# Layer norm of token tiles in pairs, four x buffers, quartered tables, folds placed singly

### What does this kernel compute?

```python
xn = layernorm(x)                         # per token, over 1024 channels
qkv = xn @ c_attn_w.T + c_attn_b          # 16 heads of 64
q_lat, k_lat, v_lat = q @ q2l_w.T, k @ kv2l_w.T, v @ kv2l_w.T   # to 32, with biases
q_lat, k_lat = rope(q_lat), rope(k_lat)
att = softmax(causal((q_lat @ wqk_w.T + b) @ k_lat.T / sqrt(32)))
s = ((att @ v_lat) @ l2o_w.T + b) @ cproj_w.T + cproj_b
h = silu(xn @ w_gate.T / 127) * (xn @ w_up.T / 127)             # 3072 hidden, int weights
out = x + s * silu(h @ w_down.T / 127)
```

### What does the change do?

The S entries become pairs of tiles: VectorE takes both tiles' statistics, ScalarE both roots, and then both are scaled. x and its normalised form have four buffers each instead of three; the raw weights have four instead of six. The first four tiles of x are loaded at once, and the load of tile t+4 follows the transpose of tile t. Each quarter of the tables is loaded after the third transpose of its chunk of four tiles, with a semaphore of its own. In `FIRST`, a "w" entry is now one fold instead of four, and folds stand between the items; `normalise` runs by another count of the clock. GpSimd waits for x once among the first weights instead of three times. The waits of TensorE and of the tables follow the four buffers.

```diff
 UNITS = [(0, 0), (0, 1), (1, 0), (1, 1), (0, 2), (1, 2), (2, 0), (2, 1), (2, 2),
          (0, 3), (1, 3), (2, 3), (3, 0), (3, 1), (3, 2), (3, 3)]
 EARLY_HT = 3
-FIRST = [("ff", 0), ("w", 0), ("q", 0),
-         ("ff", 1), ("q", 1), ("w", 1), ("q", 2), ("q", 3),
-         ("ff", 2), ("q", 4), ("q", 5), ("w", 2), ("q", 6), ("q", 7), ("q", 8),
-         ("ff", 3), ("q", 9), ("q", 10), ("q", 11), ("w", 3), ("q", 12), ("q", 13), ("q", 14),
-         ("w", 4), ("w", 5), ("q", 15)]
+FIRST = [("ff", 0), ("w", 0), ("w", 1), ("w", 2), ("w", 3), ("q", 0), ("w", 4),
+         ("ff", 1), ("w", 5), ("q", 1), ("w", 6), ("w", 7), ("q", 2), ("w", 8), ("q", 3), ("w", 9),
+         ("ff", 2), ("w", 10), ("q", 4), ("w", 11), ("q", 5), ("q", 6), ("w", 12), ("q", 7),
+         ("w", 13), ("q", 8), ("w", 14),
+         ("ff", 3), ("w", 15), ("q", 9), ("w", 16), ("q", 10), ("w", 17), ("q", 11), ("w", 18),
+         ("q", 12), ("w", 19), ("q", 13), ("w", 20), ("q", 14), ("w", 21), ("w", 22), ("w", 23),
+         ("q", 15)]
 
 FOLDS = [(kd, 2 * g + a) for g in range(4) for kd in range(2) for a in range(2)
          ] + [(2, p) for p in range(8)]
...
@@ -203,14 +205,14 @@
             emit(queue, size[queue[0][0]] - at[0])
 
 
-    tiles = list(range(NT))
+    pairs = list(range(NT // 2))
     clock = 0
 
-    def normalise(upto):
-        while tiles and tiles[0] < upto:
-            plan.append(("S", tiles.pop(0)))
-
-    normalise(6)
+    def normalise(tiles):
+        while pairs and 2 * pairs[0] < tiles:
+            plan.append(("S", pairs.pop(0)))
+
+    normalise(4)
     for what, a in FIRST:
         if what == "ff":
             normalise(4 * a + 4)
@@ -218,16 +220,15 @@
                 for kind in "GU":
                     emit([(kind, ht, a)], 8)
                     clock += 8
-                    normalise(6 + clock // 16)
+                    normalise(4 + (clock + 12) // 14)
         elif what == "w":
-            for n in range(4 * a, 4 * a + 4):
-                emit([("W", n)], 8)
-                clock += 2
+            emit([("W", a)], 8)
+            clock += 2
         else:
             normalise(4 * UNITS[a][1] + 4)
             plan.append(("Q", a))
             clock += 16
-            normalise(6 + clock // 16)
+            normalise(4 + (clock + 12) // 14)
             if a >= 1:
                 plan.append(("R", a - 1))
                 clock += 4
...
 NSLOT = 6
-NRAW = 6
+NRAW = 4
 
 W_DONE = [ITEM_NO[("BO", w[1])] if w[0] == "CF" else ITEM_NO[(w[0], w[1], 3)] for w in WEIGHTS]
...
 
-        xst = [early(1024, F32) for _ in range(3)]
-        xn = [early(1024, BF16) for _ in range(3)]
+        xst = [early(1024, F32) for _ in range(4)]
+        xn = [early(1024, BF16) for _ in range(4)]
         raw = [early(1024, BF16) for _ in range(NRAW)]
         wp = [early(4096, BF16) for _ in range(3)]
...
-        x_in = [sem("x_in%d" % b) for b in range(3)]
-        xnT_in = [sem("xnT_in%d" % b) for b in range(3)]
+        tab_in = [sem("tab_in%d" % b) for b in range(4)]
+        x_in = [sem("x_in%d" % b) for b in range(4)]
+        xnT_in = [sem("xnT_in%d" % b) for b in range(4)]
         raw_in = [sem("raw_in%d" % b) for b in range(NRAW)]
         w_in = [sem("w_in%d" % b) for b in range(NSLOT)]
...
@@ -442,22 +444,26 @@
             sy.dma_start(out=cf[:], in_=dram["cf"]).then_inc(cf_in, 16)
             sy.dma_start(out=ce, in_=dram["ce"]).then_inc(cf_in, 16)
 
-            def transpose(tt):
+            def load_x(tt):
+                sy.dma_start(out=xst[tt % 4], in_=dram["x"][tt * 128:(tt + 1) * 128, :]
+                             ).then_inc(x_in[tt % 4], 16)
+
+            for tt in range(4):
+                load_x(tt)
+            for tt in range(NT):
                 sy.wait_ge(nrm_s, tt + 1)
                 sy.dma_start_transpose(
                     out=xnT[:].rearrange("p (c t) -> p c t", c=NCT)[:, :, tt * 128:(tt + 1) * 128],
-                    in_=xn[tt % 3]).then_inc(xnT_in[tt % 3], 16)
-
-            for tt in range(NT):
-                if tt >= 3:
-                    transpose(tt - 3)
-                sy.dma_start(out=xst[tt % 3], in_=dram["x"][tt * 128:(tt + 1) * 128, :]
-                             ).then_inc(x_in[tt % 3], 16)
-                if tt == 2:
-                    sy.dma_start(out=cos_f, in_=dram["cos"]).then_inc(tab_in, 16)
-                    sy.dma_start(out=sins_f, in_=dram["sins"]).then_inc(tab_in, 16)
-            for tt in range(NT - 3, NT):
-                transpose(tt)
+                    in_=xn[tt % 4]).then_inc(xnT_in[tt % 4], 16)
+                if tt + 4 < NT:
+                    load_x(tt + 4)
+                if tt % 4 == 2:
+
+                    sl = slice(tt // 4 * 512, (tt // 4 + 1) * 512)
+                    sy.dma_start(out=cos_f[:, sl], in_=dram["cos"][:, sl]
+                                 ).then_inc(tab_in[tt // 4], 16)
+                    sy.dma_start(out=sins_f[:, sl], in_=dram["sins"][:, sl]
+                                 ).then_inc(tab_in[tt // 4], 16)
 
 
             k = ITEM_NO[("D", 7, 3)]
@@ -496,9 +502,9 @@
 
             for n in range(NSLOT):
                 weight(n)
-                if n % 2 == 1:
-
-                    po.wait_ge(x_in[n % 3], 16)
+                if n == 1:
+
+                    po.wait_ge(x_in[1], 16)
             for n in range(NRAW):
                 po.wait_ge(nrm_s, n + 1)
                 raw_tile(n)
...
@@ -751,19 +757,22 @@
             ve.wait_ge(set_v, 3)
             ve.memset(mp[:], 0.0).then_inc(set_v, 1)
 
-            def stats(tt):
-                s = st[:, tt * 16:(tt + 1) * 16]
-                x = xst[tt % 3]
-                ve.wait_ge(x_in[tt % 3], 16 * (tt // 3 + 1))
-                ve.bn_stats(s[:, 0:6], x[:, 0:512]).then_inc(stat_v, 1)
-                ve.bn_stats(s[:, 6:12], x[:, 512:1024]).then_inc(stat_v, 1)
-                ve.wait_ge(stat_v, 5 * tt + 2)
-                ve.bn_aggr(s[:, 12:14], s[:, 0:12]).then_inc(stat_v, 1)
-                ve.wait_ge(root_s, tt + 1)
-                ve.reciprocal(s[:, 14:15], s[:, 14:15]).then_inc(stat_v, 1)
-                ve.wait_ge(stat_v, 5 * tt + 4)
-                ve.tensor_scalar(s[:, 15:16], s[:, 12:13], s[:, 14:15], -1.0, ALU.mult, ALU.mult
-                                 ).then_inc(stat_v, 1)
+            def stats(pr):
+                for tt in (2 * pr, 2 * pr + 1):
+                    s = st[:, tt * 16:(tt + 1) * 16]
+                    x = xst[tt % 4]
+                    ve.wait_ge(x_in[tt % 4], 16 * (tt // 4 + 1))
+                    ve.bn_stats(s[:, 0:6], x[:, 0:512]).then_inc(stat_v, 1)
+                    ve.bn_stats(s[:, 6:12], x[:, 512:1024]).then_inc(stat_v, 1)
+                    ve.wait_ge(stat_v, 3 * tt + 2)
+                    ve.bn_aggr(s[:, 12:14], s[:, 0:12]).then_inc(stat_v, 1)
+                for tt in (2 * pr, 2 * pr + 1):
+                    s = st[:, tt * 16:(tt + 1) * 16]
+                    ve.wait_ge(root_s, tt + 1)
+                    ve.reciprocal(s[:, 14:15], s[:, 14:15]).then_inc(scale_v, 1)
+                    ve.wait_ge(scale_v, 2 * tt + 1)
+                    ve.tensor_scalar(s[:, 15:16], s[:, 12:13], s[:, 14:15], -1.0,
+                                     ALU.mult, ALU.mult).then_inc(scale_v, 1)
 
             def tables(u):
                 g, ch = UNITS[u]
@@ -776,7 +785,7 @@
                     ve.tensor_scalar(bqk[:, 4:12], bank(6)[:, 4:12], cfc("kb"), None, ALU.add
                                      ).then_inc(bias_v, 1)
                     ve.wait_ge(bias_v, 2)
-                    ve.wait_ge(tab_in, 32)
+                ve.wait_ge(tab_in[ch], 32)
                 if u >= 2:
                     ve.wait_ge(rope_mm, 2 * (u - 1))
                 ve.wait_ge(qk_mm, 2 * u + 1)
@@ -924,16 +933,19 @@
 
 
         def scalar_prog(sc):
-            def normalise(tt):
-                s = st[:, tt * 16:(tt + 1) * 16]
-                sc.wait_ge(stat_v, 5 * tt + 3)
-                sc.activation(s[:, 14:15], s[:, 13:14], AF.Sqrt, bias=cfc("eps")
-                              ).then_inc(root_s, 1)
-                sc.wait_ge(stat_v, 5 * tt + 5)
-                if tt >= 3:
-                    sc.wait_ge(xnT_in[tt % 3], 16 * (tt // 3))
-                sc.activation(xn[tt % 3], xst[tt % 3], AF.Identity, bias=s[:, 15:16],
-                              scale=s[:, 14:15]).then_inc(nrm_s, 1)
+            def normalise(pr):
+                for tt in (2 * pr, 2 * pr + 1):
+                    s = st[:, tt * 16:(tt + 1) * 16]
+                    sc.wait_ge(stat_v, 3 * tt + 3)
+                    sc.activation(s[:, 14:15], s[:, 13:14], AF.Sqrt, bias=cfc("eps")
+                                  ).then_inc(root_s, 1)
+                for tt in (2 * pr, 2 * pr + 1):
+                    s = st[:, tt * 16:(tt + 1) * 16]
+                    sc.wait_ge(scale_v, 2 * tt + 2)
+                    if tt >= 4:
+                        sc.wait_ge(xnT_in[tt % 4], 16 * (tt // 4))
```

(17 more changed lines are left out.)

### What does the profiler show before the change?

The page is one execution under the profiler, slowest core; times in us unless marked ns, Lnnn a source line. Parts: engine busy times, 40 slices in busy tenths (PEclk is TensorE's granted clock), DMA queues, the critical chain, the costliest instruction groups (busy, mean ns, idle before and its releaser), DMA issues.

```text
span 1090.9 us, 18178 instructions; the slowest of 8 cores (1083.5 to 1090.9 us)
## 1 busy us (share of the span) xinstructions
PE 922.8 (85%) x6520; PEld 347.6 (32%) x6636; DVE 590.7 (54%) x792; ACT 480.8 (44%) x519; POOL 97.3 (9%) x173
## 2 busy tenths in 40 slices
PE   0266789799999999999999889988998888889665
PEld 0022344344444444444343322222222222222111
DVE  2234344367898999989999822224114220422377
ACT  2257332322222222222222267766776676666420
POOL 2000001100000000000000011021101111100010
PEclk9988899899999999999999989999999995999889
DMA  9995424300212122121221201010110106000754
GB/s 205 184 183 108 76 40 59 58 2 1 40 20 39 21 39 31 29 39 20 40 31 28 40 1 31 1 30 1 30 30 2 30 3 106 2 1 2 243 211 164
DMA packets 40742, 60.54 MB, mean 55 GB/s; under 512 B 19664, under 2 KB 19664, under 8 KB 39376
## 3 DMA queue, kind: packets, MB, share of 16 engines
q0 software_dynamic: 15120, 27.62, 17.5%
q1 hardware_dynamic: 25536, 31.74, 10.4%
HBM read 74.39 MB, written 8.39 MB: 76 GB/s over the span
## 4 chain that ended last, share of the span: by engine, by line
PE 57%; ACT 21%; issue 7%; DMA 6%; DVE 5%; POOL 2%; SPq 1%; ACTq 0%; DVEq 0%; POOLq 0%
PE PS L530 57%; ACT pT L972 18%; DMA hbuf<-x 4%; DMA hbuf<-xT 2%; POOL pT L523 2%; DVE hbuf L877 1%; ACT hbuf L941 1%; ACT L930 1%; DVE hbuf L758 0%; DVE mp L821 0%; DVE hbuf L759 0%; ACT pT L993 0%; DMA hbuf<-wqkv 0%; SPq L467 0%; SPq L447 0%
## 5 line engine op out<-in xcount | busy, mean ns | idle before, releaser
L530 PE MATMUL PS<-xnT,ring 128*128 128x512 bf16 x1492 | 358.0, 385 | 54.1 <-DMA xnT<-hbuf 40.8
L821 DVE TENSOR_REDUCE mp<-PS 128x2 f32<-128x1024 f32 (+3 forms) x320 | 325.8, 1061 | 46.2 <-PE PS L530 43.8
L972 ACT ACTIVATE pT<-PS 128x2048 bf16<-128x2048 f32 (+3 forms) x160 | 259.4, 1621 | 139.5 <-PE PS L530 139.3
L530 PEld LDWEIGHTS PS<-xnT,ring 128*128 128x128 bf16 x1536 | 141.7, 99 | 227.4 <-issue 85.3
L530 PE MATMUL PS<-hbuf,ring 128*128 128x512 bf16 x716 | 182.9, 386 | 7.1 <-issue 6.8
L852 DVE SCALAR_TENSOR_TENSOR xnT<-xnT,PS 128x512 bf16<-128x512 bf16 x32 | 22.0, 686 | 208.7 <-ACT xnT L1002 208.7
L530 PE MATMUL PS<-qT,kT 32*128 32x512 bf16 (+4 forms) x762 | 96.5, 374 | 44.8 <-DVE hbuf L877 23.2
L993 ACT ACTIVATE pT<-PS 128x512 bf16<-128x512 f32 x96 | 57.3, 597 | 136.5 <-PE PS L530 136.5
L996 ACT ACTIVATE pT<-PS 128x512 bf16<-128x512 f32 x96 | 57.3, 596 | 134.9 <-PE PS L530 131.7
L530 PEld LDWEIGHTS PS<-hbuf,ring 128*128 128x128 bf16 x768 | 63.9, 98 | 111.2 <-issue 54.3
L530 PEld LDWEIGHTS PS<-qT,kT 32*128 32x128 bf16 (+1 forms) x768 | 30.3, 93 | 138.8 <-issue 132.5
(11 more groups left out here) (64 smaller groups left out, 537.1 us busy)
## 6 DMA issues: line engine op xcount, KB each, us to landing
hbuf<-x SPq DMA_DIRECT2D x16, 512.0 KB, 7.2
hbuf<-xT SPq DMA_DIRECT2D x8, 1024.0 KB, 16.3
out<-hbuf SPq DMA_DIRECT2D x32, 256.0 KB, 2.4
ring<-wg POOLq DMA_DIRECT2D x24, 256.0 KB, 3.8
ring<-wu POOLq DMA_DIRECT2D x24, 256.0 KB, 4.4
hbuf<-wqkv POOLq DMA_DIRECT2D x24, 256.0 KB, 7.4
ring<-wd POOLq DMA_DIRECT2D x24, 256.0 KB, 4.6
ring<-wcp POOLq DMA_DIRECT2D x8, 256.0 KB, 4.6
```

What stands on the lines that cost most here:

```text
L530: return pe.matmul(out, lhsT, rhs, start=start, stop=stop, skip_group_check=True)
L821: ve.tensor_reduce(mp_buf(t, g)[:, 2 * hp:2 * hp + 2, c], pr[:, :, 0:N], AX.X, ALU.max).then_inc(m_v, 1)
L972: sc.activation(pT[n % 2][:].rearrange("p (h q) -> p h q", h=4)[:, :, 0:N], PS[:, 2048:4096].rearrange("p (h q) -> p h q", h=4)[:, :, 0:N] ...
```

### How fast was the old version?

| | before |
|---|---|
| median of 3 runs | 1105.64 us (1092.44 to 1140.8) |
| the profiled execution | 1092.55 us |
| its span, slowest core | 1090.9 us (cores 1083.5 to 1090.9) |
| TensorE matmul busy | 922.8 us (85%) |
| VectorE busy | 590.7 us (54%) |
| ScalarE busy | 480.8 us (44%) |
| GpSimd busy | 97.3 us (9%) |
| DMA | 60.54 MB in packets, mean 55 GB/s |

### What happened to the run time?

New time over old: 0.9849, so faster.

| | before | after |
|---|---|---|
| median | 1099.04 us (4 runs) | 1076.39 us (4 runs, 1074.57 to 1079.54) |
| span of the profiled execution, slowest core | 1090.9 us | 1072.6 us |
| first product of the first chunk's gate starts | 49.05 us | 45.69 us |
| first product of the third chunk's gate starts | 128.21 us | 123.80 us |
| first product of the row maxima starts | 226.59 us | 208.56 us |

The ratio is 0.9849, 95% interval [0.9815, 0.9882]: 1.5% faster, about 16.5 us of 1092. The first medians of the kernel before, 1105.64 and 1099.04 us, contain disturbed executions that are left out of the ratio; its undisturbed time is near 1092 us.

A forecast was written before the change was run, and what follows sets the result against it. TensorE is starved in the first 226 us and the limit afterwards. Terms of 16, 9 and 8 make 33 us, less 5 about 28; from 1092.55 that is 1064, predicted 1066 us, between 1045 and 1090.

The forecast's parts named there:

- The folds' term: Front, before the row maxima: folds' readout costs TensorE 19.4 us in ten waits; spread singly between items, perhaps 8 go.
- Some 16 of the 19.10 us off TensorE's start: Start of the front: four x tiles at once, only table quarters afterwards, take some 16 us off TensorE's first large product.
- strongest way to no gain: Full DMA engines until 82 us deliver tiles no sooner, pairs block VectorE and ScalarE like the tables; ends near 1096 us.
- Pairs (half the table changes) should return about 9: Between 82 and 136 us: of 18.7 us TensorE idles, pairs with half ScalarE's table changes return about 9.
- the 5 us that were taken off for pairs: In the front: 5 us deducted from the gain because x pairs now hold VectorE and ScalarE in order.
- nothing behind the front changed its length: After 226 us: nothing changes its length, TensorE being the limit there, so about 28 us come off the end.

### Why was the prediction right in direction and too large?

The prediction summed its terms to 28 us and gave 1066 us (1045 to 1090); the kernel came out 16.5 us faster, at 1076.39 us. It gave faster by over 2% a chance of 0.73, and the gain was 1.5%. Of its terms, one was too small, two failed, and the gain is mostly not where it was expected: the start of TensorE and the middle of the front were to give 20 us (16 and 9, less 5) and gave 4.5 on the slowest core, 5.3 on the median core. That the time lies inside the range owes something to luck, since the folds gave more than was counted for them.

**The main cause: the folds stand singly.** A fold is a set of 8 small products that ScalarE reads out. With the new order of the folds alone, everything else as before, the kernel took 1080.71 us, by the ratio of the runs (0.9892) 11.8 us less than before. With the folds back in groups of four in the changed kernel it took 1097.27 us, 4 us more than before. Two item banks let only two folds run ahead of ScalarE; in a group of four TensorE idles 1.11 and 1.52 us, and on the slowest core the unit of q and k behind it takes 5.08 us instead of 3.62. A single fold between longer items leaves neither trace. Most of the other 5 us is the sooner start, below. From the third chunk's gate to the maxima the time falls from 98.38 to 84.76 us on the slowest core and from 95.43 to 84.66 on the median core. Of the slowest core's gain 8.4 us are idle time and 5.2 us shorter busy time, of the median core's some 7.3 and 3.7; the two folds that moved out of the stretch account for only about 0.5 us of the latter (0.23 us each, by the steps between a fold and the next unit).

**The folds' term (8 us of the 19.4 us of waits for their readout) was mis-sized.** The idle time came much as it said, 7.3 to 8.4 us in this stretch; it left out that products run slower behind the waits, another 3.7 to 5.2 us, so that the stretch gave 10.8 us on the median core and 13.6 on the slowest. On the slowest core the granted clock of the stretch went from 0.94 to 0.99, and around one group from 0.86 to 1.00. The page "TensorE: Matmul & The Clock Gate" of the Trainium skill describes the kind, in "A second HAM failure mode: psum-queue depth-cycling": small idle gaps between groups of products, and a throughput that suffers from re-throttling. The trace agrees in part: 1.46 us more on the unit behind two short gaps on the slowest core, but another core of the same execution ran that unit in 3.61 us behind a last gap of 1.31 us, where a third, behind the same 1.31 us, took 5.30. What decides between them stays open.

**"Some 16 of the 19.10 us off TensorE's start" failed.** This start is the first product of the first chunk's gate. The term took the whole load of x's fourth tile, 19.10 us, as the price of the tables ahead of it; 3.4 us came. The tables did leave x's way: four tiles were scaled at 23.9 us instead of some 41.5. But a transpose and not x then ended the wait, landing at 45.55 us. The trace before could have shown it: there too the second transpose took 11.61 us at its issue, and SyncE's queue was free for the fourth only at 37.94 us, 3.7 us before it was issued (41.59). In the changed kernel the fourth was issued at 37.86. The second transpose was held at its issue (the four took 2.20, 10.66, 2.81 and 1.52 us) by the four weights and four raw tiles that GpSimd asks for between 15.9 and 24.4 us. With those eight held back until the transposes had landed, the second issue took 1.25 us, the first product started at 35.75 us instead of 45.69, and the kernel took 1067.32 us, 9 us below the changed one. That start is 13.3 us before the old one (49.05), near the 16 the term wanted. With the loads of x and the first table quarter behind the first four transposes instead, the transposes still took 19.2 us to issue, the first product started at 40.62 us and the kernel took 1069.86 us, so these loads cost a part as well. The prediction named full engines, and as its strongest way to no gain that they deliver tiles no sooner; it was wrong to let only x wait on them and to forget the transposes.

**"Pairs (half the table changes) should return about 9" failed in its reason and its sum.** The term wanted 9 of the 18.7 us that TensorE idled between 82 and 136 us. In the same window it idled 11.8 us after, but the third chunk's gate starts 4.4 us sooner in it, and from 55 to 82 us TensorE idles 2.8 us more. Between the first and the third chunk's gate, the middle, the time shrank by 1.1 us on the slowest core and 2.1 on the median core. ScalarE's table loads between the two gates' starts went only from 12 to 10 by its timeline, because pairs still fall between gate readouts. What pairing gives is one round trip between ScalarE and VectorE instead of two: with the two tiles of a pair worked one after the other, table loads unchanged at 10, the middle took 88.25 us instead of 78.11 and the kernel 1083.66 us. Against single tiles in entries of their own, as before, less of that is left: in the new order of the folds the middle takes 82.13 us with single tiles, three x buffers and whole tables and 78.11 with the rest of the change, 4.0 less (3.5 on the median core), and the order itself, which brings two more folds into the middle, had cost 3.0 (1.4 on the median core). No run has pairs without the other buffers and loads, so what is theirs of this is not shown; nor has any run the 5 us that were taken off for pairs holding VectorE and ScalarE in order. The longest stalls of ScalarE in the middle do not depend on pairs at all: it waits for statistics that VectorE does only after the rotation of a unit of q and k. In the changed kernel VectorE waits 11.15 us for TensorE's products of that unit, starts on the rotation at 74.62 us and on the statistics at 77.73. ScalarE's line before:

```profile
83.10 0.29 ACT L930 ACTIVATE hbuf<-hbuf,cf_s 128x1 f32<-128x1 f32 x1 [8.81 <-DVE hbuf L761]
```

and after:

```profile
79.40 1.28 ACT L940 ACT_TABLE_LOAD   x1 [9.03 <-DVE hbuf L768]
```

Readouts of folds and gates queue behind that wait. The four raw buffers, which brought a wait of 6.8 us, are not the brake either: with six the kernel took 1076.89 us and the middle 79.71. Why the middle stays at 78 to 81 us in most of these kernels, wherever it starts, is not settled; taking the normalisation of the next tiles off its place behind the unit in the order of VectorE and ScalarE was not tried.

**Right:** nothing behind the front changed its length. The row maxima, which follow the front, start 18.0 us sooner on the slowest core, and the span is 18.3 us shorter.

### What carries over to other kernels?

A chain of small products and their readouts, on two banks, belongs singly between long items: its price is the gaps, and on some cores a slower clock behind them, which shows in the length of the next long item. Look at more than the slowest core: here it showed 13.6 us for a stretch in which the median core gained 10.8. Before the start of one transfer is moved forward, look for the wait that comes next behind it, and list what all queues have in flight at that time; here eight transfers that were needed only behind the first product cost 9 us. Two ways to take work in pairs differ: what saves is the round trip between engines, so count those, not only table loads.

### What did the runs show of the hardware?

- Of the 16 transposes that SyncE issues, the median issue took 1.23 us; the second or third took 10.66 to 11.61 us while loads that GpSimd had issued were in flight (1.25 to 3.84 us with these held back). The DMA engines' busy share, 1.10 and 1.03 from 22 to 33 us, did not tell the two cases apart.
- In the last stretch the slowest core's granted clock was lower with more short gaps: 0.91 with groups of folds, four raw buffers and 14.1 us idle (104.18 - 90.12), 0.94 with groups, six raw buffers and 11.4 us, 0.99 with single folds and 3.0 us. Cores of one execution differed with the same gaps: behind 1.31 us the same 16 products took 3.61 us on one and 5.30 on another.
- A table load on ScalarE took 1.28 us, and the next activation began at once behind it (107.08 and 108.37 us, in the kernel with the two tiles one after the other).
